# A state-space block over four batches: pipeline stages placed anew around the lent PSUM banks

## The edit

Positions are changed throughout. In the opening, the warm-up transposes of 4 and 9 give way to the second z of batch 0, which goes through bank 4 (dbu_two); the third and fourth z go through the shared bank at 1.1 and 6.1, and none is lent bank 4 after the first scans. The x-hat of batch 1 (normalized rows) moves from ScalarE to GpSimd and ahead of the scans. For the batches behind, statistics, x-hat, the transposes (now through banks 2 and 3) and the in-projection come earlier, the in-projection's four parts are spaced 6.5 units apart where it was 4.4 (5 in the first), z goes through the shared bank in its last two parts, the dtu of a batch are spread over the passes that use them, and the output projection and the skip product have new places. At the end, the last sums and the last output projection have a new order on PE.

```diff
--- before.py
+++ after.py
@@ -245,11 +245,11 @@
             put(-90.3, "act", "ada", 1, 0)
             put(-87.1, "pe", "ada_t", 1, 0)
             put(-86.5, "dve", "ada_gate")
-            put(-87.05, "pe", "warm", 4)
-            put(-86.9, "pe", "warm", 9)
             put(-84.2, "pe", "warm", 2)
             put_stage(-88, "z", 0, 0, 0.1)
             put(-89.41, "act", "z", 0, 0)
+            put_stage(-87.05, "z", 1, 0, 0.1)
+            put(-85.8, "act", "z", 1, 0)
             for c, pos in enumerate((-90, -89, -87.2, -87)):
                 put(pos, "pe", "xp", 0, 0, c)
             put(-86, "dve", "xp", 0, 0)
@@ -272,10 +272,12 @@
                 put((-83.9, -83.7)[s] if s < 2 else 2 * (s - 2) - 0.3, "dve", "diag", s, 0)
             for c in range(1, C):
                 put(5.5 + 2 * c, "pool", "dtu", c, 0)
-                put_shared(PASS * c - 6.7, "du", c, 0, 1.2)
-            put_shared(1.1, "z", 1, 0, 1.9)
-            put_borrowed(2.1, "z", 2, 0, 2.3, 4)
-            put_shared(3.5, "z", 3, 0, 1.9)
+                if c == 2:
+                    put_borrowed(PASS * c - 7.9, "du", c, 0, 1.2, 5)
+                else:
+                    put_shared(PASS * c - 6.7, "du", c, 0, 1.2)
+            put_shared(1.1, "z", 2, 0, 2.1)
+            put_shared(6.1, "z", 3, 0, 2.1)
 
         def prologue(front, b):
             first = b == 1
@@ -284,20 +286,20 @@
                 put(-86.6, "dve", "stats", 0, b)
                 put(-86.55, "dve", "mean", 0, b)
                 put(-85, "pool", "rstd", 0, b)
-                put(-64, "act", "xh", 0, b)
+                put(-84.9, "pool", "xh", 0, b)
             else:
                 for k in range(KT):
-                    put(front - 15 + 2 * k + 0.5, "dve", "stats", k, b)
-                put(front - 7.5, "dve", "mean", 0, b)
-                put(front - 7, "pool", "rstd", 0, b)
-                put(front - 2.5, "act", "xh", 0, b)
+                    put(front - 18 + 2 * k + 0.5, "dve", "stats", k, b)
+                put(front - 10.5, "dve", "mean", 0, b)
+                put(front - 10, "pool", "rstd", 0, b)
+                put(front - 6.5, "act", "xh", 0, b)
             for i in range(DC):
-                put_borrowed(front + (8.1 if first else 2.1) + 0.6 * i, "xt", i, b, 1.5, 4 + i)
+                put_borrowed(front + (8.1 if first else -3.9) + 0.6 * i, "xt", i, b, 1.5, (4 if first else 2) + i)
             if b + 1 < BATCHES:
-                put(front + (9.5 if first else 3.5), "sp", "load_x", b + 1)
+                put(front + (9.5 if first else -2), "sp", "load_x", b + 1)
             for c in range(C):
-                put_shared(front + (9.9 if first else 4.6) + 4.4 * c, "in", c, b, 2.1, pace=0.9)
-            late = front + (35.1 if first else 30.1)
+                put_shared(front + (10.5 + 5 * c if first else 0.8 + 6.5 * c), "in", c, b, 2.1, pace=0.9)
+            late = front + (35.1 if first else 31.1)
             put_shared(late, "xp", 0, b, 4.4, pace=1)
             put_shared(late + 6, "bct", 0, b, 1.2)
             put(late + 7.4, "sp", "scatter", 0, b)
@@ -311,13 +313,18 @@
             put(soft, "act", "softplus_table")
             put(soft + 0.1, "act", "softplus", 0, b)
             put(soft + 0.2, "act", "exp_table")
-            for c in range(C):
-                put(soft + 2 + 1.7 * c, "pool", "dtu", c, b)
-                put_shared(soft + 4 + 1.7 * c, "du", c, b, 1.2)
+            put(soft + 2, "pool", "dtu", 0, b)
+            put_shared(soft + 4, "du", 0, b, 1.2)
+            put(front + U + 3.3, "pool", "dtu", 1, b)
+            put_shared(front + U + 5.3, "du", 1, b, 1.2)
+            put(front + U + 21, "pool", "dtu", 2, b)
+            put_borrowed(front + U + 24.1, "du", 2, b, 1.2, 5)
+            put(front + U + 35, "pool", "dtu", 3, b)
+            put_shared(front + U + 37, "du", 3, b, 1.2)
             put_borrowed(front + 12.1, "z", 0, b, 2.6, 2, pace=1)
             put_borrowed(front + 28.1, "z", 1, b, 2.6, 2, pace=1)
-            put_shared(front + (43.1 if first else 47.1), "z", 2, b, 2.6, pace=1)
-            put_borrowed(front + 60.1, "z", 3, b, 2.6, 2, pace=1)
+            put_shared(front + (43.1 if first else 42.1), "z", 2, b, 2.6, pace=1)
+            put_shared(front + (46.5 if first else 45.5), "z", 3, b, 2.6, pace=1)
             for s in range(SETS):
                 put(front + (48, 48.1, 50, 52, 55, 57)[s], "sp", "diag", s, b)
 
@@ -337,7 +344,7 @@
 
         def epilogue(front, b):
             for i in range(DC):
-                put_shared(front + (25.5, 42.1)[i], "o", i, b, 4.8, "dve", pace=1.1)
+                put_shared(front + ((25.5, 53.3) if b + 2 < BATCHES else (10, 30))[i], "o", i, b, 4.8, "dve", pace=1.1)
 
         first_prologue()
         for b in range(BATCHES):
@@ -354,12 +361,13 @@
         for b in range(BATCHES):
             for c in range(C):
                 q = b * C + c
-                put(q * PASS - (8 if b > 0 else 3) if q > 0 else -4, "act", "skip", c, b)
+                put(q * PASS - 2.5 if q > 0 else -4, "act", "skip", c, b)
                 put(q * PASS + SUM_LAG + (3.25 if q > 0 else 1), "pe", "y_start", b, c)
                 for j in range(J):
                     g = group_no(b, c, j)
 
-                    put(2 * g + 2 + SUM_LAG + (1.3 if j == 0 else 0), "pe", "sum", b, c, j)
+                    lag = SUM_LAG + (1.3 if j == 0 else 0) if q < BATCHES * C - 1 or j < 2 else 3.1
+                    put(2 * g + 2 + lag, "pe", "sum", b, c, j)
                     put(2 * g + 2, "pool" if g < G - 1 else "dve", "prod", b, c, j)
                     for n in range(2):
                         i = 2 * g + n
@@ -384,13 +392,13 @@
                 put(-1 if b == 0 else (b * C - 1) * PASS + 2 * j + 5, "sp", "load_c", j, b)
         for c in range(C):
             put(UNITS + (-7.1 + 1.1 * c if c < C - 1 else SUM_LAG + 5), "pe", "o", 0, last, c)
-            put(UNITS + (-3.8 + 1.1 * c if c < C - 1 else SUM_LAG + 5.1), "pe", "o", 1, last, c)
+            put(UNITS + (-3.8, -2.2, 3.3, SUM_LAG + 5.1)[c], "pe", "o", 1, last, c)
         for i in range(DC):
             put(UNITS + 20 + i, "dve", "o", i, last)
             put(UNITS + 20 + i, "sp", "o", i, last)
         free = -80
         for pos, _, kind, j, b, lag, reader, pace in sorted(waiting):
-            pos = max(pos, free + 0.1)
+            pos = max(pos, free + (0.5 if pos > 0 else 0.1))
             put_stage(pos, kind, j, b, pace)
             free = pos + lag
             put(pos + lag, reader, kind, j, b)
@@ -410,11 +418,12 @@
 
         spare = [dbu_four[:, i * T:(i + 1) * T] for i in range(4)] + [dbu_two[:, i * T:(i + 1) * T] for i in range(2)]
         own = {("xt", 0): work_ps[:], ("xt", 1): spare[3], ("in", 0): y_ps[:], ("in", 1): spare[2],
-               ("in", 2): spare[4], ("in", 3): spare[5], ("z", 0): spare[1], ("xp", 0): work_ps[:],
+               ("in", 2): spare[4], ("in", 3): spare[5], ("z", 0): spare[1], ("z", 1): spare[4], ("xp", 0): work_ps[:],
                ("bct", 0): spare[3], ("dt", 0): spare[2], ("dt", 1): y_ps[:], ("dt", 2): work_ps[:],
                ("dt", 3): y_ps[:], ("du", 0): spare[1]}
         before = {("in", 0): ("ada", 0), ("xp", 0): ("xt", 0), ("bct", 0): ("xt", 1),
-                  ("dt", 0): ("in", 1), ("dt", 1): ("in", 0), ("dt", 2): ("xp", 0), ("dt", 3): ("dt", 1), ("du", 0): ("z", 0)}
+                  ("dt", 0): ("in", 1), ("dt", 1): ("in", 0), ("dt", 2): ("xp", 0), ("dt", 3): ("dt", 1), ("du", 0): ("z", 0), ("z", 1): ("in", 2)}
+        lent[0, 0] = [("z", 1, 0)]
         bank_of = {}
         previous = {}
         holder = ("dt", 2, 0)
@@ -602,6 +611,13 @@
                         pool.wait_ge(rstd_ready, b + 1)
                         pool.wait_ge(minus_ready, b)
                         nc.gpsimd.tensor_tensor(shift_rows[:], minus_mean[:], rstd[:], ALU.mult).then_inc(shift_ready, 1)
+                elif what[0] == "xh":
+                    b = what[2]
+                    pool.wait_ge(rstd_ready, b + 1)
+                    for k in range(KT):
+                        op = nc.gpsimd.tensor_scalar(x_sb[:, k, :], x_sb[:, k, :], mean_var[:, k, 0:1], rstd[:, k:k + 1],
+                                                     ALU.subtract, ALU.mult)
+                    op.then_inc(xh_ready, 1)
                 elif what[0] == "dtu":
                     multiply_dt_u(nc.gpsimd, pool, *what[1:])
 
@@ -714,7 +730,7 @@
                 elif what[0] == "warm":
 
                     for _ in range(what[1]):
-                        nc.tensor.transpose(spare[4][:, 0:P], ident[:], ident[:])
+                        nc.tensor.transpose(spare[5][:, 0:P], ident[:], ident[:])
                 elif what[0] == "ada":
                     ada_products(what[1])
                 elif what[0] == "ada_t":
```

## The program it belongs to

```python
ada = silu(c) @ ada_w.T + ada_b
shift, scale, gate = split(ada, 3)
xn = layernorm(x, ln_g, ln_b) * (1.0 + scale) + shift
x_in, z = split(xn @ in_proj_w.T, 2)
u = silu(causal_conv4(x_in, conv_w) + conv_b)
dt_r, B, C = split(u @ x_proj_w.T, [64, 80])
dt = softplus(dt_r @ dt_proj_w.T + dt_proj_b)
A = -exp(A_log)
# for every t:
h = h * exp(dt_t[:, :, None] * A) + (dt_t * u_t)[:, :, None] * B_t[:, None, :]
y_t = einsum('bdn,bn->bd', h, C_t)
# then:
y = (y + u * D_param) * silu(z)
out = x + gate * (y @ out_proj_w.T)
```

## Where the time went without the edit

| what | before |
|---|---|
| time, median of 3 runs | 440.01 us (439.25 to 440.69) |
| the profiled execution's own time | 440.3 us |
| its span in the profile | 438.2 us |
| PE busy, matmuls | 391.3 us (89%) |
| VectorE (DVE) busy | 354.3 us (81%) |
| GpSimd (POOL) busy | 323.9 us (74%) |
| ScalarE (ACT) busy | 305.3 us (70%) |
| first scan, last scan start | 35.7 us, 424.8 us |

### Its profile

The page is one execution under the profiler, slowest core; times in us unless marked ns, Lnnn a source line. Parts: engine busy times, 40 slices in busy tenths (PEclk is TensorE's granted clock), DMA queues, the critical chain, the costliest instruction groups (busy, mean ns, idle before and its releaser), DMA issues.

```text
span 438.2 us, 9081 instructions
## 1 busy us (share of the span) xinstructions
PE 391.3 (89%) x3652; PEld 282.4 (64%) x3652; DVE 354.3 (81%) x385; ACT 305.3 (70%) x437; POOL 323.9 (74%) x165
## 2 busy tenths in 40 slices
PE   8997598789998989799997999889998988989895
PEld 5543375557676766566676875666767777677773
DVE  3469287889788798978878799887878899898992
ACT  3458878468789769597695869587787779656520
POOL 2014395668879988667779988686969999999880
PEclk9999899899999999999998999999999999999999
DMA  8509510000145420000137510000118710000201
GB/s 275 193 3 327 202 50 0 1 0 2 8 145 193 168 75 1 1 1 27 4 122 238 194 50 2 1 1 24 8 32 258 257 57 1 1 25 1 73 1 48
DMA packets 25768, 33.70 MB, mean 77 GB/s; under 512 B 12800, under 2 KB 15616, under 8 KB 25728
## 3 DMA queue, kind: packets, MB, share of 16 engines
q1 hardware_dynamic: 25728, 33.13, 23.6%
HBM read 29.22 MB, written 3.90 MB: 76 GB/s over the span
## 4 chain that ended last, share of the span: by engine, by line
PE 31%; DVE 9%; POOL 9%; issue 8%; ACT 5%; POOLq 0%; DVEq 0%
PE y_ps L769 11%; POOL prod L589 7%; DVE h L1011 7%; PE work_ps L706 5%; PE dbu_two L757 4%; PE dbu_four L757 4%; POOL dtu L491 2%; ACT d_a L906 2%; PE work_ps L675 2%; DVE u L968 1%; PE dbu_four L670 1%; PE work_ps L666 1%; PE work_ps L701 1%; ACT sz L824 1%; DVE sz L1027 1%
## 5 line engine op out<-in xcount | busy, mean ns | idle before, releaser
L589 POOL TENSOR_TENSOR prod<-h,c_rep 128x1024 f32<-128x1024 f32 x127 | 298.3, 2376 | 73.6 <-DVE h L1011 72.6
L906 ACT ACTIVATE d_a<-dt,a_neg 128x512 f32<-128x512 f32 x256 | 177.3, 721 | 60.1 <-DVE h L1011 59.7
L1011 DVE TENSOR_TENSOR_SCAN h<-d_a,dbu_four 128x512 f32<-128x512 f32 x160 | 184.7, 1200 | 16.5 <-PE dbu_four L757 13.4
L769 PE MATMUL y_ps<-ident,prod 128*128 128x128 f32 x1024 | 136.5, 278 | 0.0
L1011 DVE TENSOR_TENSOR_SCAN h<-d_a,dbu_two 128x512 f32<-128x512 f32 x96 | 112.7, 1202 | 24.5 <-PE dbu_two L757 21.6
L769 PEld LDWEIGHTS y_ps<-ident,prod 128*128 128x128 f32 x1024 | 115.0, 142 | 26.7 <-issue 17.8
L757 PEld LDWEIGHTS dbu_two<-diag,dtu_rows 64*128 64x128 f32 x768 | 47.7, 190 | 26.4 <-issue 21.3
L757 PEld LDWEIGHTS dbu_four<-diag,dtu_rows 32*128 32x128 f32 (+1 forms) x1280 | 47.0, 186 | 27.1 <-issue 16.5
L757 PE MATMUL dbu_two<-diag,dtu_rows 64*128 64x128 f32 x768 | 56.8, 288 | 6.5 <-ACT sz L860 3.4
L757 PE MATMUL dbu_four<-diag,dtu_rows 32*128 32x128 f32 (+1 forms) x1280 | 56.1, 283 | 5.6 <-DVE h L1011 5.6
L666 PE MATMUL work_ps<-xn,w_x 128*128 128x512 f32 x48 | 25.4, 635 | 9.5 <-DVE u L968 7.3
(11 more groups left out here) (129 smaller groups left out, 318.6 us busy)
## 6 DMA issues: line engine op xcount, KB each, us to landing
c_rep<-c_dram SPq DMA_DIRECT2D x32, 512.0 KB, 4.8
diag<-diag_dram SPq DMA_DIRECT2D x24, 128.0 KB, 3.8
x_sb<-in_x_rows SPq DMA_DIRECT2D x4, 512.0 KB, 3.6
xt_sb<-in_x_cols SPq DMA_DIRECT2D x4, 512.0 KB, 4.2
out_cols<-xt_sb SPq DMA_DIRECT2D x8, 256.0 KB, 2.1
diag<-in_ada_w SPq DMA_DIRECT2D x3, 512.0 KB, 6.6
diag<-diag_dram SPq DMA_DIRECT2D x24, 64.0 KB, 2.4
diag_dram<-diag SPq DMA_DIRECT2D x8, 128.0 KB, 6.5
```

Of the source, the lines that this page charges most:

```text
L589: nc.gpsimd.tensor_tensor(prod[:, g % RP].rearrange("p n t -> p (n t)"), h[:, g % RH].rearrange("p n t -> p (n t)"), c_rep[:, j, :], ALU.m ...
L769: op = nc.tensor.matmul(y_ps[:, k * P:(k + 1) * P], lhsT=prod[:, g % RP, n, k * P:(k + 1) * P], rhs=ident[:], is_transpose=True, start=Fal ...
L906: nc.scalar.activation(d_a[:, i % RA, :], dt[:, q % RT, :], ACT.Exp, scale=a_neg[:, a_col:a_col + 1]).then_inc(da_ready, 1)
L1011: nc.vector.tensor_tensor_scan(h[:, g % RH, n, :], d_a[:, i % RA, :], dbu, 0.0, ALU.mult, ALU.add).then_inc(scan_done, 1)
```

## A guess before measuring

VectorE's scans and GpSimd's products were taken as near their limits, so only their idle time could be saved. 440.0 - 7 - 4 + 0.3 = 429.3 us; predicted 429.5 us, range 423 to 437.

## On the chip

Slower: a run takes 5.4% more time than it did.

| what | before | after |
|---|---|---|
| time, median | 439.63 us (438.65 to 440.69, 4 runs) | 463.54 us (461.38 to 464.35, 4 runs) |
| ratio, 95% interval | | 1.0536 (1.0491 to 1.058) |
| the profiled execution's own time | 440.3 us | 463.35 us |
| its span | 438.2 us | 461.6 us |
| DVE, POOL, ACT busy | 354.3, 323.9, 305.3 us | 353.7, 329.0, 303.7 us |

What follows compares the result with a forecast made beforehand.

Steps and rivals of the forecast that it cites:

- The opening: VectorE's 8.55 us idle before the seventh scan goes; seventh scan near 43.7 us, tenth near 48.2; 7 us kept.
- the giving back in GpSimd: After the opening, GpSimd has dtu and products to catch up, which gives back about 1 us of the lead.
- The cost of the second z: The z between the products of the opening, before the scans, may cost 0.3 us.
- The middle: From 61 to 415 us, new spacing of in-projection, banks and dtu saves a sixth, 4 us, of 25.6 us dbu waits.
- The strongest way to slower: Transposes and projections of batches 2 and 3 ahead of awaited sets: 5 us in each of three batches, 448 us; slower 0.07.
- The end: The new order at the end of the kernel is worth at most some tenths of a us.

## Review

### Why the prediction was wrong

The forecast was 429.5 us, faster; the kernel takes 463.54 us, slower by 5.4%.

**The main cause.** In batches 1 and 2 the change moves two copies each of the gated y out of the shared bank work_ps, on ScalarE, from ahead of a silu block to behind it (table load, silu of z, table load: 4.5 us) or behind the silu in it (silu of u, with an exponential and its table loads ahead: 6.4 us). PE's next piece for that bank waits, and the dbu of the scans stands behind that piece: scans of batch 1 wait 5.66 and 6.76 us for it. Four stretches of eight units take 32.5 us more, against a gain of 10.1 us in batch 0. With only the four copies of the changed kernel moved ahead of the blocks on ScalarE, it took 447.95 us: 15.6 of the 23.9 us of loss. With only the silu blocks of the unchanged kernel moved ahead of the same copies, it took 461.86 us, a loss of 21.6 us. So this order is a sufficient cause of a loss of this size, and undoing it returns two thirds. The cause is shown for those two thirds; the rest is below.

The Trainium skill, in "PSUM — Partial Sum Buffer", section "Engine vs sequencer instructions", says that ScalarE's queue is strictly first in, first out and that matmuls start in program order. The traces agree: the copy ran 5.0 us after its transpose was done, and the dbu behind the waiting in-projection waited with it.

**The opening.** The prediction said that the copy of z out of a lent bank, behind softplus, holds the seventh scan for 8.55 us, that this scan would start near 43.7 and the tenth near 48.2 (56.3 before, where the trace has 56.14), and that 7 us would stay. The mechanism was right: 43.76 and 47.70 us. For the opening by itself the size was too large: the kernel before with the opening alone took 435.44 us, 4.8 us less. The lead of 8.7 us shrank to 5.4 by the seventeenth scan, since the fourth z, now in work_ps, is copied at 50.38 and makes the set of the thirteenth scan 4.80 us late (2.17 before). The prediction had looked for the giving back in GpSimd, not in the same bank and queue some units on. In the changed kernel that set waits 3.35 us and the seventeenth scan is 6.9 us ahead, the first scan of batch 1 10.5 us: there, with the rest of the change in place, more than 7 us stood at the end of batch 0. Which other part gave it was not tried.

**The cost of the second z.** The prediction added 0.3 us. No cost of that size is seen: the first scan started at 35.3 us, 35.7 before, and in the six other traces, with or without the second z there, at 35.3 to 36.0.

**The middle, the step that failed.** "The new spacing of the in-projection, the banks and dtu over the pass should take away some of this. I estimate a sixth, 4 us." DVE's waits for dbu grew from 25.6 to 43.8 us instead, and those of the convolution's taps for ScalarE from 5.8 to 17.3. The step read the size of a wait and took a rearrangement for a cure of it, without laying the new places beside ScalarE's silu blocks, whose positions (13 and 26 units into the batch) the change leaves alone. By the positions, the copy at the second block goes from 89.1 to 90.4 (the block is at 90.0): 0.9 units come from the fourth part of the in-projection, later by its spacing of 6.5 units, and 0.4 from the wider gap that the change keeps between users of the shared bank. The second part, earlier, now stands ahead of the other copy, which goes from 74.3 to 77.5 (block at 77.0). With only the spacing put back to 4.4 units the changed kernel took 449.06 us, 14.5 us less; its stretches at the second block of the two batches shrank by 16.8 us, those at the first by 2.4, since there the transposes of dtu take the place ahead of the copy.

**The strongest way to slower** had PE's transposes and projections ahead of the sets, with 5 us in each of three batches, 448 us. The place was right, PE before the sets; the cause named, PE's own work, was not, and the size was too small: 17.0 and 15.5 us in the four stretches of two batches, where it had 5 in each of three.

**The end** was put at some tenths. From the start of the last scan to the end of the span it took 13.4 us before and takes 11.7: 1.7 us. No run had this part alone.

**The clock made the stands dearer.** PE's clock has two levels, 2.4 GHz (granted clock 1.00) and 1.2 GHz (0.50). After PE had been idle for 3.94 us, the granted clock from 168 to 172 us was 0.57 of full speed, near the lower level, and a set of dbu took 1.97 us where it takes 1.16 at 1.00. After the stand at the second block it was 0.51 from 194 to 199 us. The time windows of the changed kernel (window, length, PE busy, granted clock, DMA share, GB/s):

```profile
163.00:168.00 5.00, 1.06 (x3) 1.00 0.00 0
168.00:172.00 4.00, 4.00 (x26) 0.57 0.02 4
172.00:176.00 4.00, 3.35 (x50) 1.00 0.00 0
186.00:190.00 4.00, 2.62 (x28) 1.00 0.00 0
190.00:194.00 4.00, 0.00 (x0) 0.77 0.00 0
194.00:199.00 5.00, 4.92 (x16) 0.51 0.00 0
```

In the unchanged kernel the clock is 1.00 in all of these windows. Worked out from the rows, PE loses 0.43 x 4 + 0.49 x 5 = 4.2 us of full speed in this batch: an estimate of what the clock adds to the 17.0 us of the two stretches. The Trainium skill, in "TensorE: Matmul & The Clock Gate", section "What's actually happening", says that an idle array falls to 1.2 GHz; these rows agree.

**What stays open.** With the copies mended the changed kernel is still 12.5 us above the kernel with the opening alone (447.95 against 435.44 us); with the spacing also back to 4.4 (443.92 us) it is 8.5 above. Almost all of it lies in batches 1 and 2, which take 108.5 and 105.3 us in the last of these kernels and 100.7 and 98.3 with the opening alone. A part of that is seen: behind the first silu block ScalarE comes late to the copy of the third in-projection, and VectorE's tap waits 4.57 us in each of two batches where it waited 1.39, 6.4 us in all; and one set in each waits 3.75 us where it waited 1.66. Neither was tried alone. The spread of dtu is not the fault: with the copies ahead of the blocks and the spacing at 4.4, putting it back cost 5.7 us (449.66 against 443.92 us), and the last eight units of batch 0 went from 9.2 to 13.9 us. The earlier transposes through other banks, the z and the output projection were not run apart.

### What to carry to other kernels

Where several users share one buffer and every engine keeps its order, list for each user the engine that empties the buffer and what stands in that engine's queue just ahead; a long block there (a switch of tables) costs the engine that waits as much as work of its own. Four moves by 0.6 units were worth 15.6 us here, because each crossed such a block. When a change respaces work, lay the new positions beside the blocks that did not move before crediting it with shorter waits; and follow a lead that the opening wins through the next users of the same bank before taking it for the end.

### What the runs showed of the hardware

X-hat on 128x256 blocks with two operands of one value a partition takes 2.5 times as long on GpSimd as on ScalarE. It delayed no scan: GpSimd's next piece, its first product, starts at 37.76 us. The changed kernel (in the kernel before, ScalarE needed 2.08 us for the same four):

```profile
28.96 5.22 POOL L618 TENSOR_SCALAR x_sb<-x_sb,mean_var,rstd 128x256 f32<-128x256 f32 x4
```

A switch of ScalarE's tables costs its load and nothing visible more: the load at 165.08 us takes 1.28 us and the copy behind it starts at 166.37. The Trainium skill, in "ScalarE: Activation LUTs", section "What ACT_TABLE_LOAD costs", gives about 1283 ns for the load, which the rows show, and a drain of about 1380 ns on top, which they do not; here the measurement decides, and a silu block is 4.5 us long, not 7.3 (an estimate with two such drains).

The granted clock is not fixed by the order of work. With the four copies moved ahead, the trace has 0.51 in two stretches of 3 us in batch 3 (PE was busy for 2.2 and 2.0 of the 4 us ahead), and batch 3 takes 82.7 us from its first scan to its last; the changed kernel, with the same order there, has 1.00 and takes 79.9 us. That the drops make the difference is read from two traces, not tried.
